# A gated four-layer network on one core: another order in the first step, one spread sum per pair of weight halves, and a last pair finished tile by tile

## The chip, the core and the metric

The kernel runs on one core of one Trainium2 chip. The core has a matrix engine (PE, with its weight loads PEld), a vector engine (DVE), an activation engine (ACT), GpSimd (POOL) and a queue engine that issues transfers (SP). Each engine works through its own instructions in order, and waits on semaphores for the others. The metric is the device time of one execution in microseconds (us). Three runs of the kernel before took 2388.67, 2389.55 and 2390.37 us, median 2389.55.

## The reference

`x` has shape (64, 16, 8, 1024). Four layers follow each other, all of this form (weights, bias and threshold of their own):

```python
def _gn(v, G=32, eps=1e-5):                      # group normalisation without scale and shift
    g = v.reshape(B_, H_, W_, G, C_ // G)
    m = jnp.mean(g, axis=(1, 2, 4), keepdims=True)
    s = jnp.var(g, axis=(1, 2, 4), keepdims=True)
    return ((g - m) / jnp.sqrt(s + eps)).reshape(v.shape)

def _conv_ref(coeffs, W, b, threshold):
    gate = jax.nn.sigmoid(jnp.einsum('bcnd,ed->bcne', coeffs, W) + b)
    gated = coeffs * gate
    return jnp.where(jnp.abs(gated) < threshold, 0.0, gated)

x = x + _conv_ref(_gn(x), W, b, threshold)       # four times
```

So each layer is a product of 8192 rows of 1024 values by a 1024 x 1024 matrix, with a normalisation ahead of it and a gate, a threshold and a residual sum behind it.

## The kernel before

**Steps.** Channels lie on the 128 partitions. A step takes 8 samples, that is two blocks of 512 rows; a layer has 8 steps and the kernel 32. In a step the input forms four quarters: B11, B21 (first block, channels 0 to 511 and 512 to 1023) and B12, B22 (second block). A quarter is loaded as two "pairs", each of two 128-channel chunks by 512 rows.

**Products in split precision.** Each float32 operand is held as two float16 parts, n_hi and n_lo for the input, w_hi and w_lo for the weights, and a product is three passes: n_hi by w_hi, n_hi by w_lo, n_lo by w_hi, each of four matmuls of 128x128 by 128x512. A "tile" is these twelve matmuls into one PSUM bank. Steps 1 to 31 use a Strassen form: seven phases of four tiles instead of eight. The seven phases need sums of weight quarters, which POOL forms (`combine`), and sums of input quarters (T1 to T4). Step 0 has eight plain phases of four tiles (`FIRST_PHASES`), with phases 0 and 1 accumulating into the same banks, and so 2 and 3, 4 and 5, 6 and 7; the weight sums are formed beside it.

**Weights.** A 1024 x 1024 matrix is handled in four pieces e = 0 to 3, each of two halves. ACT sums the absolute values of a half (`sum_piece`, L708, one 128x1024 pass and one accumulator readout for each half). PE spreads the sums over all partitions with a product by an identity matrix (`spread_sums`, L546). DVE takes the larger of the spread values as a bound and makes a power-of-two scale of it (`scale_weights`, L896 to L910). Then ACT writes w_hi (`high_weights`, L728) and DVE w_lo (`low_weights`, L924), in up to five parts for each e. For layer 0 the halves land in `t_a`, `t_b`, `u_sum` and `v_sum`, and all of this is done in step 0. The pieces of layers 1 to 3 are prepared one after the other in every second step before their layer; `spread_sums` is issued by PE between tiles.

**Inputs.** For each pair DVE takes statistics (`statistics`, L843), and for two pairs at a time a transpose and an aggregate; POOL makes coefficients (`coefficients`, L1016 to L1024); DVE spreads them (`spread_coef`, L862). ACT normalises (L660, eight 128x128 instructions for a pair); in step 0 DVE normalises every second pair (L874). ACT then casts to n_hi (`first_high_part` L683, later `high_part` L677), and n_lo is a difference formed by POOL or DVE (`first_low_part` L882 and L1045, `low_part` L888 and L1039).

**Behind the product.** For one pair of output tiles ("post"): DVE adds saved products (L790), ACT applies the sigmoid to the two tiles (L642), DVE multiplies by the normalised input (`gating`, L825), ACT takes absolute values (L650), DVE applies the threshold (`keep`, L832), POOL issues a transfer that adds x from memory into the result (`add`, L1033), and SP stores it when that has landed (`store_sum`, L454). The ring of results, `gated`, has four places.

**What sets the order.** Each engine's order is written out by hand for the opening of step 0. From there a table gives each operation a slot; a step has 14 slots, and every engine walks the slots in order. `FIRST_HIGH_WEIGHT_SLOT` and `FIRST_LOW_WEIGHT_SLOT` hold the slots of layer 0's later weight parts, `FIRST_PREP` those of piece (1, 0), the first of layer 1, which is prepared within step 0. The bank that its spread sum goes to is used by phase 6 of step 0, so PE waits there for DVE's bound:

```python
if (i, e) == (6, 0):
    pe.wait_ge(w_max_ready, prep_index(1, 0) + 1)
```

Of the kernel before, what the change touches and what calls it, by code (L numbers as in the profile page):

```python
# [20 lines left out]
W_SUM_LIMIT = 8192.0  # L21
# [31 lines left out]
FIRST_LOW_ON_DVE = {(B11, 0): 1, (B11, 1): 2, (B21, 0): 3}  # L53
FIRST_LOW_ON_POOL = {(B21, 1): 1, (B12, 0): 2, (B12, 1): 3, (B22, 0): 4, (B22, 1): 5}
# [37 lines left out]
SUM_WEIGHT_SLOT = [3, 4]  # L92
# [6 lines left out]
FIRST_PREP = {"load": [-SLOTS], "sum": [1, 2], "scale": [8], "combine": [13, 14, 15, 18], "high": [12, 14, 17, 21],  # L99
              "low": [13, 15, 19, 22], "store": [14, 16, 20, 23]}  # L100
PREP = {"load": [LOAD_WEIGHT_SLOT], "sum": SUM_WEIGHT_SLOT, "scale": [SCALE_WEIGHT_SLOT], "combine": COMBINE_SLOT,
# [4 lines left out]
                          (3, 4): 10, (3, 2): 11, (2, 3): 13, (3, 3): 13}  # L106
FIRST_LOW_WEIGHT_SLOT = {(0, 2): 4, (0, 3): 6, (1, 2): 7, (1, 3): 7, (0, 4): 8, (1, 4): 8, (2, 2): 11, (2, 4): 12,
                         (3, 4): 12, (3, 2): 13, (2, 3): 14, (3, 3): 14}
# [7 lines left out]
def build(nc, x_dram, w_dram, b_dram, thr_dram, w_split, out_dram):  # L116
# [6 lines left out]
    with ExitStack() as ctx:  # L123
# [20 lines left out]
        split_hi = sb("split_hi", [P, 2, QUARTER * P], F16)  # L144
        split_lo = sb("split_lo", [P, 2, QUARTER * P], F16)
# [12 lines left out]
        w_sum = sb("w_sum", [P, QUARTER, 2], F32)  # L158
# [21 lines left out]
        summed = [sem(f"summed{r}") for r in range(GATED_RING)]  # L180

# [28 lines left out]
        w_combined = sem("w_combined")  # L210
        w_hi_ready = sem("w_hi_ready")
# [97 lines left out]
        def low_count(step, phase, pair):  # L309
# [3 lines left out]
            first = len(FIRST_LOW_ON_POOL if on_pool else FIRST_LOW_ON_DVE)  # L313
            return first + len(order) * (step - 1) + order.index((phase, pair)) + 1
# [4 lines left out]
        def wait_first_low(engine, quarter, pair):  # L319
            if (quarter, pair) in FIRST_LOW_ON_POOL:  # L320
                engine.wait_ge(lo_pool, FIRST_LOW_ON_POOL[quarter, pair])
            else:
                engine.wait_ge(lo_dve, FIRST_LOW_ON_DVE[quarter, pair])

# [14 lines left out]
        def post_of(slot):  # L339
# [80 lines left out]
        def weights_done(layer, e, part):  # L420

            if layer > 0:
                return len(FIRST_PARTS) + 4 * (prep_index(layer, e) - QUARTER) + part + 1
# [8 lines left out]
        def _(sp):  # L432
# [66 lines left out]
            for slot in range(-SLOTS, SLOTS * steps + 5):  # L499
# [16 lines left out]

        @block.tensor
        def _(pe):
            passes = [(w, n, k) for w, n in ((w_hi, n_hi), (w_lo, n_hi), (w_hi, n_lo)) for k in range(QUARTER)]

            def tile(step, phase, e):
# [3 lines left out]
                for w, n, k in passes:  # L525
# [5 lines left out]
                    if step == 1 and k == 0 and w is w_hi and n is n_hi and phase in (S2_T2, S1_T1, S3_T3, S4_B22):  # L531
                        pe.wait_ge(w_lo_ready, weights_done(0, e, {S2_T2: 2, S4_B22: 2, S3_T3: 3, S1_T1: 4}[phase]))
# [649 lines left out]
```

## Time and profile before

| | |
|---|---|
| median of three runs | 2389.55 us |
| the profiled execution | 2388.63 us, span 2387.0 us |
| PE busy | 2347.9 us (98%), 10864 matmuls |
| DVE, ACT, POOL busy | 1963.4 (82%), 1975.5 (83%), 1858.4 us (78%) |
| mean granted clock of PE | 0.995 |
| chain that ended last | PE 94% |

Times in all views are us from the span's start. "Busy" of PE is modelled, since matmuls are pipelined: four matmuls that follow each other at 0.86 us are shown as 1.03 us. PE is busy without a break from 140 to 2360 us, so what is not matmul time lies in the first 130 us and behind the last matmul. A granted clock of 1.0 is the upper of its two levels, 2.4 GHz; 0.5 is the lower, 1.2 GHz.

### The profile page before, as it was taken

To read this page: it belongs to the slowest core of one execution; us is meant where nothing else is said; L and a number is where in the kernel's file an instruction comes from. 1 tells how busy PE (TensorE), PEld (TensorE's weight loads), DVE (VectorE), ACT (ScalarE), POOL (GpSimd) and SP (SyncE) were. 2 spreads that over 40 slices of the span, in tenths; PEclk is the share of its full clock that TensorE was granted. 3 is DMA by queue.
4 is the path that set the end of the run, shared out by engine and by line. 5 is a ranking of instruction groups with operands and counts; after the bars stand their busy time and mean duration, and the time that the engine had idled before them with its cause. 6 is when DMAs were issued, how large, how long until landed. Compare 5 with 4: busy or idle time off the path is not lost.

```text
span 2387.0 us, 32807 instructions
## 1 busy us (share of the span) xinstructions
PE 2347.9 (98%) x10864; PEld 1067.4 (45%) x10864; DVE 1963.4 (82%) x2681; ACT 1975.5 (83%) x3422; POOL 1858.4 (78%) x1401
## 2 busy tenths in 40 slices
PE   6999999999999999999999999999999999999997
PEld 3444444444444444444444444444444444444443
DVE  8887888888888888888879888888887787777764
ACT  7988988889788889888898888898887887887863
POOL 3888878888788887878878787887878877777763
PEclk9999999999999999999999999999999999999999
DMA  5667776679877688676997766777797776666755
GB/s 212 172 177 202 196 206 177 184 190 257 263 200 192 165 219 212 181 204 160 291 250 182 217 165 184 209 201 192 189 262 202 206 174 179 162 153 179 185 115 133
DMA packets 244203, 465.66 MB, mean 195 GB/s; under 512 B 16448, under 2 KB 37952, under 8 KB 244032
## 3 DMA queue, kind: packets, MB, share of 16 engines
q1 hardware_dynamic: 174400, 329.32, 39.4%
q0 software_dynamic: 69632, 134.23, 33.9%
q8 instruction: 86, 1.41, 0.2%
q14 instruction: 85, 0.70, 0.1%
HBM read 307.25 MB, written 156.24 MB: 194 GB/s over the span
## 4 chain that ended last, share of the span: by engine, by line
PE 94%; DVE 3%; POOL 1%; issue 1%; ACT 0%; DMA 0%; POOLq 0%; SPq 0%; ACTq 0%; DVEq 0%
PE banks L535 94%; DVE w_lo L924 1%; DVE stats L843 1%; DVE n L874 0%; DMA xs<-x_t 0%; PE banks L546 0%; DVE gated L825 0%; ACT banks L650 0%; DVE gated L832 0%; POOL gated L1033 0%; DVE n_lo L882 0%; DVE n_lo L888 0%; POOL n_lo L1045 0%; POOL coef_turned L1020 0%; DVE group_stats L854 0%
## 5 line engine op out<-in xcount | busy, mean ns | idle before, releaser
L535 PE MATMUL banks<-n_lo,w_hi 128*128 128x512 f16 x3472 | 891.3, 379 | 0.4 <-POOL n_lo L1039 0.4
L535 PE MATMUL banks<-n_hi,w_hi 128*128 128x512 f16 x3472 | 891.1, 379 | 0.0
L535 PE MATMUL banks<-n_hi,w_lo 128*128 128x512 f16 x3472 | 890.8, 379 | 0.0
L660 ACT ACTIVATE n<-xs,coef 128x128 f32<-128x128 f32 x2016 | 836.4, 499 | 4.7 <-DVE coef L862 4.7
L642 ACT ACTIVATE banks<-banks,bias,z_scale 128x512 f32<-128x512 f32 x512 | 361.5, 742 | 288.7 <-DVE banks L790 284.4
L535 PEld LDWEIGHTS banks<-n_lo,w_hi 128*128 128x128 f16 x3472 | 339.6, 98 | 410.3 <-POOL n_lo L1039 0.8
L535 PEld LDWEIGHTS banks<-n_hi,w_lo 128*128 128x128 f16 x3472 | 339.7, 98 | 409.5
L535 PEld LDWEIGHTS banks<-n_hi,w_hi 128*128 128x128 f16 x3472 | 339.8, 98 | 407.3
L832 DVE SCALAR_TENSOR_TENSOR gated<-banks,threshold,gated 128x1024 f32<-128x1024 f32 x256 | 328.4, 1283 | 112.3 <-ACT banks L650 108.9
L1033 POOL DMA_DIRECT2D gated<-out_t x192 | 235.5, 1226 | 224.6 <-DVE gated L832 222.0
L843 DVE BATCH_NORM_STATS2 stats<-xs 128x6 f32<-128x256 f32 x1024 | 353.9, 414 | 10.9 <-DMA xs<-x_t 5.8
L1039 POOL TENSOR_TENSOR n_lo<-t_b,n_hi 128x1024 f16<-128x1024 f32 x124 | 281.6, 2271 | 66.0 <-ACT n_hi L677 66.0
L650 ACT ACTIVATE banks<-gated 128x1024 f32<-128x1024 f32 x256 | 260.8, 1019 | 83.9 <-DVE gated L825 83.9
L825 DVE SCALAR_TENSOR_TENSOR gated<-banks,n 128x1024 f32<-128x1024 f32 x256 | 307.9, 1203 | 25.5 <-ACT banks L642 15.1
L1039 POOL TENSOR_TENSOR n_lo<-n,n_hi 128x1024 f16<-128x1024 f32 x93 | 249.6, 2684 | 0.0
L1039 POOL TENSOR_TENSOR n_lo<-t_a,n_hi 128x1024 f16<-128x1024 f32 x93 | 221.4, 2380 | 0.0
L790 DVE TENSOR_TENSOR banks<-u_sum,banks 128x1024 f32<-128x1024 f32 x124 | 151.6, 1222 | 73.6 <-PE banks L535 73.4
L677 ACT ACTIVATE n_hi<-n 128x1024 f16<-128x1024 f32 x186 | 195.3, 1051 | 2.7 <-PE banks L535 2.7
L790 DVE TENSOR_TENSOR u_sum<-u_sum,banks 128x1024 f32<-128x1024 f32 x124 | 150.3, 1212 | 36.3 <-PE banks L535 36.3
L790 DVE TENSOR_TENSOR v_sum<-u_sum,banks 128x1024 f32<-128x1024 f32 x62 | 75.6, 1220 | 125.5 <-PE banks L535 125.5
L888 DVE TENSOR_TENSOR n_lo<-n,n_hi 128x1024 f16<-128x1024 f32 x93 | 171.3, 1842 | 0.0
L1077 POOL TENSOR_TENSOR t_b<-n,t_b 128x1024 f32<-128x1024 f32 x62 | 160.2, 2584 | 14.0 <-DVE split_lo L924 14.0
(96 smaller groups left out, 1962.8 us busy)
## 6 DMA issues: line engine op xcount, KB each, us to landing
out_t<-gated SPq DMA_DIRECT2D x256, 512.0 KB, 6.0
xs<-out_t SPq DMA_DIRECT2D x192, 512.0 KB, 6.1
gated<-out_t POOLq DMA_DIRECT2D x192, 512.0 KB, 7.2
xs<-x_t SPq DMA_DIRECT2D x64, 512.0 KB, 5.8
gated<-x_t POOLq DMA_DIRECT2D x64, 512.0 KB, 7.3
landed<-w_t SPq DMA_DIRECT2D x24, 512.0 KB, 4.6
w_split<-split_hi SPq DMA_DIRECT2D x84, 128.0 KB, 4.7
w_split<-split_lo SPq DMA_DIRECT2D x84, 128.0 KB, 3.6
```

The source lines that it names most:

```text
L535: last = nc.tensor.matmul(banks[:, bank(step, phase, e // 2).start + e % 2, :], w[:, phase, e, k * P:(k + 1) * P], n[:, quarter, k, :], st ...
L642: last = nc.scalar.activation(z, z, ACT.Sigmoid, bias=bias[:, layer, QUARTER * half + e:QUARTER * half + e + 1], scale=z_scale[:, layer, e ...
L650: nc.scalar.activation(z_of(step, post), gated[:, n % GATED_RING, :, :], ACT.Abs).then_inc(magnitudes, 1)
L660: last = nc.scalar.activation(of_sample(to, s), of_sample(src, s), ACT.Identity, scale=coef[:, b % 2, 0, col:col + 1], bias=coef[:, b % 2, ...
L677: nc.scalar.activation(n_hi[:, q % N_RING, 2 * pair:2 * pair + 2, :], src, ACT.Copy).then_inc(hi_ready, 1)
L790: nc.vector.tensor_tensor(product if to is None else to[:, rows, :], saved[:, rows, :], product, ALU.add).then_inc(ready, 1)
L825: nc.vector.scalar_tensor_tensor(out=gated[:, n % GATED_RING, :, :], in0=z_of(step, post), scalar=1.0 / X_SCALE, in1=normed(post_quarter(p ...
L832: nc.vector.scalar_tensor_tensor(out=gated[:, n % GATED_RING, :, :], in0=z_of(step, post), scalar=threshold[:, layer:layer + 1], in1=gated ...
L843: last = nc.vector.bn_stats(stats[:, :, col:col + 2].rearrange("p v s -> p s v"), half)
L888: nc.vector.tensor_tensor(n_lo[:, q, rows, :], low_source(step, phase, pair), n_hi[:, q, rows, :], ALU.subtract).then_inc(lo_dve, 1)
L1033: nc.gpsimd.dma_start(gated[:, r, :, :], src[blk + c, chunk:chunk + 2].rearrange("a p n -> p a n"), accum_op=ALU.add).then_inc(summed[r], 16)
L1039: nc.gpsimd.tensor_tensor(n_lo[:, q, rows, :], low_source(step, phase, pair), n_hi[:, q, rows, :], ALU.subtract).then_inc(lo_pool, 1)
```

## The change

It has three parts.

1. **Step 0.** SP loads the first two pairs of x ahead of all weights. The normalising is dealt out by half pairs (`FIRST_NORM_ON_ACT`, `FIRST_NORM_ON_DVE`) rather than whole pairs; all eight low parts of step 0 are POOL's, where DVE had three. ACT and DVE have another order in the opening. Parts (3, 2), (3, 4) and (3, 3) of the weights go to slots 15 to 18, from 10 to 14. The bound of piece (1, 0) is at slot 7 instead of 8, and its spread sum is ahead of tile (5, 2) instead of (5, 0). Layers 1 to 3 and layer 0 count their weight parts on separate semaphores.
2. **Spread sums.** `sum_weights` sums both halves of a piece in one 128x2048 pass, and the spread is one product instead of two. The bound is now of the sum of both halves, with `W_SUM_LIMIT` twice as large.
3. **The end.** The last pair of the last step (C21, second pair) is finished by single tiles: sum, sigmoid, gating, magnitude and threshold of tiles 0 and 1 follow each other. For the last two pairs x is loaded into the ring of inputs earlier in the last step, and added by POOL (the pair before the last, and tile 0) and DVE (tile 1) instead of by a transfer; the last two tiles are stored one by one.

The core of the diff:

```diff
-W_SUM_LIMIT = 8192.0
+W_SUM_LIMIT = 16384.0
-FIRST_LOW_ON_DVE = {(B11, 0): 1, (B11, 1): 2, (B21, 0): 3}
-FIRST_LOW_ON_POOL = {(B21, 1): 1, (B12, 0): 2, (B12, 1): 3, (B22, 0): 4, (B22, 1): 5}
+FIRST_NORM_ON_ACT = [(1, 0), (3, 1), (2, 0), (4, 0), (4, 1), (6, 0), (6, 1), (7, 0)]
+FIRST_NORM_ON_DVE = [(0, 0), (0, 1), (1, 1), (2, 1), (3, 0), (5, 0), (5, 1), (7, 1)]
...
-FIRST_PREP = {"load": [-SLOTS], "sum": [1, 2], "scale": [8], "combine": [13, 14, 15, 18], "high": [12, 14, 17, 21],
+FIRST_PREP = {"load": [-SLOTS], "sum": [1], "scale": [7], "combine": [13, 14, 15, 18], "high": [12, 14, 17, 21],
...
 FIRST_LOW_WEIGHT_SLOT = {(0, 2): 4, (0, 3): 6, (1, 2): 7, (1, 3): 7, (0, 4): 8, (1, 4): 8, (2, 2): 11, (2, 4): 12,
-                         (3, 4): 12, (3, 2): 13, (2, 3): 14, (3, 3): 14}
+                         (2, 3): 14, (3, 2): 16, (3, 4): 17, (3, 3): 18}
...
+            load_x(0, 0)
+            load_x(0, 1)
             for e in range(2):
-                load_x(0, e)
                 load_piece(0, e, 0)
                 load_piece(0, e, 1)
...
-                pe.wait_ge(w_summed, 2 * n + 2)
-                for h in range(2):
-                    last = nc.tensor.matmul(spread_bank(layer, e)[:, h * P:(h + 1) * P],
-                                            w_sum[:, e, h:h + 1].to_broadcast([P, P]), identity[:],
-                                            start=True, stop=True)
-                last.then_inc(w_spread, 1)
+                pe.wait_ge(w_summed, n + 1)
+                nc.tensor.matmul(spread_bank(layer, e)[:, 0:P], w_sum[:, e:e + 1].to_broadcast([P, P]), identity[:],
+                                 start=True, stop=True).then_inc(w_spread, 1)
...
-                    if (i, e) == (5, 0):
+                    if (i, e) == (5, 2):
                         pe.wait_ge(kept, nth(0, C21) + 1)
                         spread_sums(1, 0)
...
-            def sum_piece(layer, e, h):
+            def sum_weights(layer, e):
...
-                nc.scalar.activation(dump if layer == 0 else dump[:], landing(layer, e, h), ACT.Abs,
-                                     accum_out=w_sum[:, e, h:h + 1]).then_inc(w_summed, 1)
+                nc.scalar.activation(dump, pieces, ACT.Abs, accum_out=w_sum[:, e:e + 1]).then_inc(w_summed, 1)
...
+            def load_last_x(pair):
...
+            def store_last_tile(i):
+                sp.wait_ge(last_tiles[i], 1)
...
+                sp.dma_start(out_dram[blk + c, chunk + i], gated[:, last_ring, i, :]).then_inc(stored[last_ring], 16)
...
+            for i in range(2):
+                last_gate(i)
+            for i in range(2):
+                last_magnitude(i)
...
-                if r == 0 and step > 1:
+                if r == 0 and 1 < step < steps:
                     sum_c21(step - 1, 1)
+                if slot == SLOTS * steps:
+                    last_sum(0)
...
+            last_sum(1)
+            for i in range(2):
+                last_gating(i)
+            for i in range(2):
+                last_keep(i)
+
+            dve.wait_ge(last_kept, 2)
+            dve.wait_ge(x_loaded[last_x(1)], 16 * ((8 * steps + 1) // X_RING + 1))
+            nc.vector.tensor_tensor(gated[:, last_ring, 1, :], gated[:, last_ring, 1, :], xs[:, last_x(1), 1, :],
+                                    ALU.add).then_inc(last_tiles[1], 1)
...
+                if (step, post) == (LAST, C21):
+                    pool.wait_ge(x_loaded[last_x(0)], 16 * (8 * steps // X_RING + 1))
+                    nc.gpsimd.tensor_tensor(gated[:, r, :, :], gated[:, r, :, :], xs[:, last_x(0), :, :], ALU.add)\
+                        .then_inc(last_added, 1)
+                    return
...
             coefficients(0)
+            first_low_part(B11, 0)
+            first_low_part(B11, 1)
             coefficients(1)
+            first_low_part(B21, 0)
             first_low_part(B21, 1)
...
+            pool.wait_ge(last_kept, 1)
+            pool.wait_ge(x_loaded[last_x(1)], 16 * ((8 * steps + 1) // X_RING + 1))
+            nc.gpsimd.tensor_tensor(gated[:, last_ring, 0, :], gated[:, last_ring, 0, :], xs[:, last_x(1), 0, :],
+                                    ALU.add).then_inc(last_tiles[0], 1)
```

**ACT in the opening of step 0.** Here the halves of pieces 0 to 3 are `t_a`, `t_b`, `u_sum` and `v_sum`, and `n11` and `n21` are the quarters B11 and B21. Before:

```order
L708 ACTIVATE w_hi,w_sum<-t_a 128x2x512
L708 ACTIVATE w_lo,w_sum<-t_a 128x2x512
L708 ACTIVATE w_hi,w_sum<-t_b 128x2x512
L708 ACTIVATE w_lo,w_sum<-t_b 128x2x512
L728 ACTIVATE w_hi<-t_a,w_scale 128x2x512
L660 ACTIVATE n11<-xs,coef 128x128 x8
L683 ACTIVATE n_hi<-n11 128x1024 x2
L728 ACTIVATE w_hi<-t_b,w_scale 128x2x512
```

With the change the same place reads:

```order
L764 ACTIVATE w_hi,w_sum<-t_a 128x4x512
L711 ACTIVATE n11<-xs,coef 128x128 x4
L764 ACTIVATE w_hi,w_sum<-t_b 128x4x512
L734 ACTIVATE n_hi<-n11 128x1024 x2
L764 ACTIVATE w_hi,w_sum<-u_sum 128x4x512
L783 ACTIVATE w_hi<-t_a,w_scale 128x2x512
L764 ACTIVATE w_hi,w_sum<-v_sum 128x4x512
L783 ACTIVATE w_hi<-t_b,w_scale 128x2x512
```

The casts of B11 (`n_hi<-n11`) and four of the eight normalising instructions now stand ahead of the first w_hi, and so does the sum of the third piece; the sum of the fourth stands right behind that first w_hi, ahead of the second one.

**DVE in the second half of step 0**, around the bound of piece (1, 0). `n21` in the first row is the gating of the second C21 pair. Before:

```order
L825 SCALAR_TENSOR_TENSOR gated<-banks,n21 128x1024
L832 SCALAR_TENSOR_TENSOR gated<-banks,threshold,gated 128x1024
L924 SCALAR_TENSOR_TENSOR w_lo<-t_b,w_scale,w_hi 128x2x512
L924 SCALAR_TENSOR_TENSOR w_lo<-t_b,w_scale,w_hi 128x512
L843 BN_STATS stats<-xs 128x2x3 x4
L849 STREAM_TRANSPOSE stats_turned<-stats 128x96
L854 BN_AGGR group_stats<-stats_turned 128x2
L896 TENSOR_REDUCE w_max<-banks 128x1
```

With the change:

```order
L903 SCALAR_TENSOR_TENSOR gated<-banks,n21 128x1024
L910 SCALAR_TENSOR_TENSOR gated<-banks,threshold,gated 128x1024
L971 TENSOR_REDUCE w_max<-banks 128x1
L974 TENSOR_SCALAR w_max<-w_max 128x1
L977 RECIPROCAL w_inv<-w_max 128x1
```

The reduction `w_max<-banks` (L896, then L971) moved ahead of two low weight parts, four statistics, a transpose and an aggregate.

**DVE at the end of the program**, from the threshold of the second C12 pair on. Before:

```order
L832 SCALAR_TENSOR_TENSOR gated<-banks,threshold,gated 128x1024
L825 SCALAR_TENSOR_TENSOR gated<-banks,n21 128x1024
L790 TENSOR_TENSOR banks<-u_sum,banks 128x1024
L832 SCALAR_TENSOR_TENSOR gated<-banks,threshold,gated 128x1024
L825 SCALAR_TENSOR_TENSOR gated<-banks,n21 128x1024
L832 SCALAR_TENSOR_TENSOR gated<-banks,threshold,gated 128x1024
```

With the change:

```order
L910 SCALAR_TENSOR_TENSOR gated<-banks,threshold,gated 128x1024
L903 SCALAR_TENSOR_TENSOR gated<-banks,n21 128x1024
L882 TENSOR_TENSOR banks<-u_sum,banks 128x512
L910 SCALAR_TENSOR_TENSOR gated<-banks,threshold,gated 128x1024
L882 TENSOR_TENSOR banks<-u_sum,banks 128x512
L887 SCALAR_TENSOR_TENSOR gated<-banks,n21 128x512 x2
L893 SCALAR_TENSOR_TENSOR gated<-banks,threshold,gated 128x512 x2
L1097 TENSOR_TENSOR gated<-gated,xs 128x512
```

The sum of the last pair is two of half the size, one ahead of the threshold of the pair before it and one behind; gating and threshold of the last pair are two each, and an addition of x follows.

## Rows read from the trace of the kernel before

**Rows 1.** The page: its span, and its row of result stores.

```profile
span 2387.0 us, 32807 instructions
...
out_t<-gated SPq DMA_DIRECT2D x256, 512.0 KB, 6.0
```

**Rows 2.** Windows: from:to, length, busy us (count) by engine, granted clock, DMA share, GB/s.

```profile
400.00:2000.00 1600.00, 1600.00 (x7433) 728.22 (x7431) 1350.86 (x1810) 1358.62 (x2365) 1287.35 (x963) 1.00 0.77 205
```

**Rows 3.** Timeline, PE, opening: start, us, engine, line, operation, tiles, count [idle before].

```profile
17.89 1.98 PE L563 MATMUL banks<-n_hi,w_hi 128*128 128x512 f16 x4 [4.04 <-ACT n_hi L683]
...
31.16 1.89 PE L563 MATMUL banks<-n_hi,w_lo 128*128 128x512 f16 x4 [2.96 <-DVE w_lo L924]
...
38.38 1.03 PE L563 MATMUL banks<-n_hi,w_hi 128*128 128x512 f16 x4
```

**Rows 4.** Timeline, PE, from phase 5 of step 0 to step 1.

```profile
79.82 0.61 PE L546 MATMUL banks<-identity,w_sum 128*128 128x128 f32 x4
80.27 1.03 PE L563 MATMUL banks<-n_hi,w_hi 128*128 128x512 f16 x4
...
93.78 1.02 PE L563 MATMUL banks<-n_hi,w_hi 128*128 128x512 f16 x4 [3.00 <-issue]
...
98.92 1.03 PE L563 MATMUL banks<-n_hi,w_lo 128*128 128x512 f16 x4
...
129.23 0.60 PE L535 MATMUL banks<-n_lo,w_hi 128*128 128x512 f16 x2 [0.36 <-POOL n_lo L1039]
```

**Rows 5.** Timeline, ACT, step 0.

```profile
6.23 1.06 ACT L708 ACTIVATE w_hi<-t_a 128x1024 f16<-128x1024 f32 x1 [3.24 <-DMA t_a<-w_t]
...
10.15 1.06 ACT L708 ACTIVATE w_hi<-t_b 128x1024 f16<-128x1024 f32 x1 [1.49 <-DMA t_b<-w_t]
...
12.40 0.19 ACT L708 ACTIVATION_READ_ACCUMULATOR w_lo<-t_b 128x1 f32 x1
12.49 1.13 ACT L728 ACTIVATE w_hi<-t_a,w_scale 128x1024 f16<-128x1024 f32 x1
13.53 3.22 ACT L660 ACTIVATE n<-xs,coef 128x128 f32<-128x128 f32 x8
16.78 2.00 ACT L683 ACTIVATE n_hi<-n 128x1024 f16<-128x1024 f32 x2
...
73.39 0.71 ACT L728 ACTIVATE w_hi<-t_a,w_scale 128x512 f16<-128x512 f32 x1
```

**Rows 6.** Timeline, POOL and DVE, steps 0 and 1.

```profile
79.17 2.14 POOL L1045 TENSOR_TENSOR n_lo<-n,n_hi 128x1024 f16<-128x1024 f32 x1
...
93.32 0.36 DVE L896 TENSOR_REDUCE w_max<-banks 128x1 f32<-128x256 f32 x1
...
127.04 2.13 POOL L1039 TENSOR_TENSOR n_lo<-n,n_hi 128x1024 f16<-128x1024 f32 x1
```

**Rows 7.** Timeline, the end: PE, DVE, ACT, POOL and SP.

```profile
2367.53 1.22 DVE L825 SCALAR_TENSOR_TENSOR gated<-banks,n 128x1024 f32<-128x1024 f32 x1 [0.30 <-ACT banks L642]
...
2368.78 1.03 ACT L650 ACTIVATE banks<-gated 128x1024 f32<-128x1024 f32 x1 [1.29 <-DVE gated L825]
2368.86 1.03 PE L535 MATMUL banks<-n_lo,w_hi 128*128 128x512 f16 x4
...
2371.13 1.28 DVE L832 SCALAR_TENSOR_TENSOR gated<-banks,threshold,gated 128x1024 f32<-128x1024 f32 x1
2371.26 1.42 ACT L642 ACTIVATE banks<-banks,bias,z_scale 128x512 f32<-128x512 f32 x2 [1.45 <-DVE banks L790]
...
2376.81 1.20 POOL L1033 DMA_DIRECT2D gated<-out_t  x1 [2.90 <-DVE gated L832]
...
2383.59 0.37 SPq L454 DMA_DIRECT2D out_t<-gated  x1
```

**Rows 8.** Timeline, POOL, two weight sums of the same size, the first beside DVE.

```profile
44.32 4.64 POOL L1087 TENSOR_TENSOR t_a<-t_a 128x512 f32<-128x512 f32 x1 [1.74 <-DVE w_lo L924]
49.04 1.27 POOL L1091 TENSOR_TENSOR t_a<-t_a 128x512 f32<-128x512 f32 x1
```

More of the change, by code:

```diff
@@ L180, in build @@
         summed = [sem(f"summed{r}") for r in range(GATED_RING)]
+        last_added = sem("last_added")
+        last_products_added = sem("last_products_added")
+        last_gates = sem("last_gates")
+        last_gated = sem("last_gated")
+        last_magnitudes = sem("last_magnitudes")
+        last_kept = sem("last_kept")
+        last_tiles = [sem(f"last_tile{i}") for i in range(2)]
         stats_ready = sem("stats_ready")
@@ L262, in wait_normed @@
             if step > 0:
-                engine.wait_ge(normed_act, 8 + 16 * (step - 1) + 2 * j + 2)
-            elif j % 2 == 0:
-                engine.wait_ge(normed_act, j + 2)
-            else:
-                engine.wait_ge(normed_dve, j + 1)
+                engine.wait_ge(normed_act, len(FIRST_NORM_ON_ACT) + 16 * (step - 1) + 2 * j + 2)
+            else:
+                on_act, on_dve = ([order.index((j, c)) + 1 for c in range(2) if (j, c) in order]
+                                  for order in (FIRST_NORM_ON_ACT, FIRST_NORM_ON_DVE))
+                if on_act:
+                    engine.wait_ge(normed_act, max(on_act))
+                if on_dve:
+                    engine.wait_ge(normed_dve, max(on_dve))
         def bank(step, phase, pair):
@@ L312, in low_count @@
             order = [q for q in itertools.product(range(PHASES), range(2)) if (q in LOW_ON_POOL) == on_pool]
-            first = len(FIRST_LOW_ON_POOL if on_pool else FIRST_LOW_ON_DVE)
-            return first + len(order) * (step - 1) + order.index((phase, pair)) + 1
+            return (8 if on_pool else 0) + len(order) * (step - 1) + order.index((phase, pair)) + 1
         def wait_low(engine, step, phase, pair):
@@ L319, in wait_first_low @@
         def wait_first_low(engine, quarter, pair):
[L320 to L323, printed above, removed]
+            engine.wait_ge(lo_pool, first_split_pair(quarter, pair))
         def low_source(step, phase, pair):
@@ L345, in post_of, with last_x @@
                 step, r = step - 1, SLOTS
-            if step < 1 or step >= steps or r not in POST_SLOT:
+            if step < 1 or step >= steps or r not in POST_SLOT or (step, POST_SLOT[r]) == LAST_PAIR:
                 return None
             return step, POST_SLOT[r]
+        LAST = steps - 1
+        LAST_PAIR = (LAST, C21 + 1)
+        last_ring = (POSTS * steps - 1) % GATED_RING
+        def last_x(pair):
+            return (8 * steps + pair) % X_RING
         def norms_of(slot):
@@ L422, in weights_done @@
             if layer > 0:
[L423 removed]
+                return 4 * (prep_index(layer, e) - QUARTER) + part + 1
             return FIRST_PARTS.index((e, part)) + 1
@@ L954, in _ @@
             aggregate(2)
-            first_low_part(B21, 0)
+            low_weights(0, 0, 1)
+            spread_coef(2)
+            normalise(5, 0)
+            normalise(5, 1)
             statistics(0, 6)
```

210 lines of the change are left out of this document (129 added, 81 removed).

## The prediction

> **What bounds the kernel now.** I read the windows first: from 400 to 2000 us PE is busy for all of 1600 us at the full clock [rows 2]. There a change of the other engines can win nothing, and only work taken from PE itself counts. Then the timeline of PE alone, in the opening and behind the last matmul, for its waits. There are three. In the opening PE starts its first tile at 17.89, waits again for w_lo, and begins phase 1 of step 0 at 38.38, though four tiles need only 4 x 2.59 = 10.4 us at the pace of 0.863 us for four matmuls [rows 3]. At phase 6 it stands for 3.0 us until 93.78, and needs 5.14 us for the next 16 matmuls, until 98.92, where 3.45 would do: a loss of 1.69 at the lower clock [rows 4]. The reduction that releases it ran from 93.32 to 93.68 [rows 6]. Last comes the end: PE is done at 2368.86 + 1.03 = 2369.89, the span at 2387.0, so 17.1 us are one chain without PE [rows 1, 7]. Between the two stretches only spread sums interrupt the tiles; four small matmuls cost 80.27 - 79.82 = 0.45 us [rows 4].
>
> **Opening, up to phase 1.** Transfers land one after the other: the second at 6.2, the fifth at 10.15, so 1.3 us apart [rows 5]. With both x pairs first, piece 0 is whole as the fourth, at 8.9. The sum over 2048 columns is not in this trace. Two passes of 1.06 with two readouts of 0.19 bound it above at 2.5, one such pass below at 1.25; 512 columns more cost 1.13 - 0.71 = 0.42, so 1.06 + 0.84 + 0.19 = 2.1, which I take [rows 5]. ACT then runs: sum 8.9 to 11.0, half a pair normalised (half of 3.22) to 12.6, second sum to 14.7, the casts of B11 (2.00) to 16.7, third sum to 18.8, first w_hi (1.13) to 19.9 [rows 5]. PE starts there, 2.0 later than the 17.89 of before. Its first pass takes 1.7 at the lower clock; then it waits for the fourth sum at 22.0 and its spread; two more passes at the lower clock end near 26.0, and three tiles at the full clock near 33.8. w_lo comes in time: DVE has the second to fourth low parts ready about one tile ahead of PE, as each w_hi now follows its scale directly. So phase 1 begins at 33.8 instead of 38.38, 4.6 earlier; at the lower clock for one tile more it is 2.0. The moves of the three low parts to POOL cost nothing there, as POOL is idle until then but for coefficients; B21's second part is due when PE is in its last pass of the first tile of phase 1, near 36, and POOL ends it near 35.
>
> **Opening, what is late next.** In phase 5 PE reads the second half of n_lo of B22 in its first tile, at 80.27 + 2 x 0.863 + 0.43 = 82.4 before, and POOL had it at 79.17 + 2.14 = 81.3, only 1.1 ahead [rows 4, 6]. PE would now be there at 82.4 - 0.45 (the spread sum moves behind tile 1) - 4.6 = 77.4. POOL's part hangs on the slots of ACT and DVE, which start when normalising is over. ACT has three half pairs to do at that point instead of two, 1.6 more; DVE has one pair less in two halves and a low part more, and both sums of piece (1, 0) become one of 2.1 instead of two of 1.25. I take 80.3, nearer to the old row; bounds are 77.4 (as much earlier as PE) and 82.9 (1.6 later). So PE waits 80.3 - 77.4 = 2.9 us, like the two waits of 3.0 before. Such a wait cost 1.69 at phase 6, and in phase 0, where 20 matmuls from 31.16 to 38.38 took 7.22 instead of 4.32, it cost 2.9 [rows 3, 4]; I take 2.3. Phase 6 then starts at 80.3 + 0.43 + 7.77 + 0.22 + 2.3 = 91.0, with no wait of its own: the bound stands ahead of two low parts and the statistics now, near 87. Before, it started in effect at 93.78 + 1.69 = 95.5. Gain 4.5. The next gate is POOL's low part in step 1, ended at 127.04 + 2.13 = 129.17, for which PE waited 0.36 [rows 4, 6]. It has to come 4.1 earlier too. Three w_hi and three w_lo of the fourth piece leave the slots ahead of it, some 2.4 us on either engine, and its chain starts earlier with DVE's bound. I leave 0.1 for a remaining wait: **opening 4.4**, bounds -2.5 (this part not earlier at all: only the 0.36 goes, and a wait of some 4 us costs the 2.9 at the lower clock) and 9.6 (no wait anywhere: 4.6 + 3.0 + 1.69 + 0.36).
>
> **Spread sums.** Eleven of the later twelve still lie between tiles, each half as long: 11 x 0.225 = **2.5**; bounds 0 (the cost is the switch and not the count) and 5.0. ACT's pass in one piece is 2.1 at once but 0.4 less in sum. In the steps with slack [rows 2] that hides; if not, see the last rival.
>
> **The end.** From PE's last matmul at 2369.9, by rows 7 with half sizes priced as 0.58 of the whole (0.71 to 1.13 in 5 is 0.63; a fixed part stays): DVE's gating of the pair before ends at 2368.75, then the first half sum, hidden; threshold of that pair behind ACT's magnitude, 2369.84 to 2371.12; second half sum to 2371.8; sigmoid (half of 1.42) to 2372.5; gating of tile 1 to 2373.3, its magnitude to 2373.9, its threshold behind tile 0's to 2374.7. POOL adds tile 0 from 2374.05, 1.27 for 512 columns [rows 8], to 2375.3. DVE's addition reads two tiles of the same memory: beside DVE's low weights POOL's sum took 4.64 instead of 1.27 [rows 8], so I let it wait for POOL: 2375.3 to 2376.0. Without the wait it is 0.6 less.
>
> The Trainium skill, SBUF — State Buffer, "Who interferes with whom", says that a DVE instruction with two SBUF inputs and a GpSimd instruction that reads SBUF exclude each other for the whole instruction. By that rule, with which the 4.64 agrees, the end comes out as just worked; by overlap, 0.6 earlier.
>
> SP stores the last tile at 2376.1; the last store of before took 2387.0 - 2383.59 = 3.4 to the end of the span [rows 1, 7], which gives 2379.5. The tile is half as large, but two whole stores lie close ahead of it. **End 7.5 less**; bounds 4.0 (a store takes the 6.0 of the page's row [rows 1] and 0.9 to the end) and 8.8. The issue and landing of one adding transfer, 2376.81 to 2383.59 [rows 7], is what goes; the two loads of x that replace two of them lie in the last step, where SP has no other loads.
>
> **Sum.** 4.4 + 2.5 + 7.5 = 14.4. The profiled execution took 2388.63, which gives 2374.2; it lies 0.9 under the median of the runs, so I say 2375.0 for a median.
>
> **Rivals.**
> B: the low part in step 1 is as late as before, since POOL's other work is unchanged. Speaks for it: POOL ended it only after PE wanted it already [rows 4, 6]. Against: fewer weight parts ahead. Opening 0.4: 2379.0; up to 2381.9 where the clock falls on that wait.
> C: POOL's parts come as much earlier as PE, and no wait is left. For: DVE loses a normalised pair and three low parts. Against: ACT has more to do ahead of its slots. Opening 9.6: 2369.8.
> D, slower than before: ACT's sum in one piece stands in front of a cast, the low part behind it comes late, and PE waits in each of the twelve steps that prepare a piece. If all 2.1 us fall on PE's path, 12 x 2.1 = 25.2: 2375.0 + 25.2 = 2400. It decides from 1.2 us for each of the twelve (14.4 / 12). For: PE's margin in step 1 was negative [rows 4]. Against: PE never waits between 400 and 2000 [rows 2], and ACT has 0.4 less to do for each piece.
> That the change doesn't do what it says is possible at the end alone: the last tile's store could queue behind two whole ones, which is the bound of 4.0 above: 2378.5.
>
> **How the numbers follow.** My forecast has 0.63, B 0.17, C 0.14, D 0.06. The forecast's own range is 2371 to 2379 (end 4.0 to 8.8, opening 2 to 6). The range that holds 8 in 10 takes in B and C with some room: 2369.5 to 2382.0. Under 0.2% (4.8 us) a measurement can't be told from no change. Slower by more is D alone, 0.06; within it is the upper edge of B with a long end, 0.02; faster 0.92.
>
> **What would show it.** Right: the first tile at about 20 and phase 1 at 33 to 35; one wait of 2 to 4 us in phase 5 on POOL's n_lo, followed by the lower clock, and none at phase 6; a wait under 1 us, or none, in phase 1 of step 1; spread sums of two matmuls in 0.22; 9 to 10 us from the last matmul to the span's end. Wrong: PE idle on ACT's or POOL's account beyond 140 us; a wait in step 1 of over 2 us; an end of over 13 us.

## The result, and the profile after

The changed kernel takes 2383.08 us (median of 11 runs, 2382.65 to 2383.90), the kernel before 2388.81 (11 runs, 2387.70 to 2390.78): ratio 0.9975, interval 0.9967 to 0.9982. It is 5.7 us faster where 14.4 were forecast, and lies outside the predicted range of 2369.5 to 2382.0. The profiled execution took 2382.65 with a span of 2380.9. The timeline of PE after, and one row of its page:

```profile
20.39 1.87 PE L605 MATMUL banks<-n_hi,w_hi 128*128 128x512 f16 x4 [0.33 <-ACT w_hi L783]
...
32.86 1.03 PE L605 MATMUL banks<-n_hi,w_hi 128*128 128x512 f16 x4
...
53.99 1.04 PE L605 MATMUL banks<-n_hi,w_lo 128*128 128x512 f16 x4 [1.50 <-DVE w_lo L999]
...
81.52 0.61 PE L605 MATMUL banks<-n_lo,w_hi 128*128 128x512 f16 x2 [2.75 <-POOL n_lo L1141]
...
86.24 0.38 PE L588 MATMUL banks<-identity,w_sum 128*128 128x128 f32 x2
...
112.36 1.03 PE L578 MATMUL banks<-n_hi,w_hi 128*128 128x512 f16 x4
...
128.83 1.04 PE L578 MATMUL banks<-n_hi,w_hi 128*128 128x512 f16 x4 [0.77 <-DVE gated L910]
...
139.88 0.94 PE L578 MATMUL banks<-n_lo,w_hi 128*128 128x512 f16 x2 [3.52 <-POOL n_lo L1135]
...
144.59 1.03 PE L578 MATMUL banks<-n_hi,w_hi 128*128 128x512 f16 x4
...
163.92 0.61 PE L578 MATMUL banks<-n_lo,w_hi 128*128 128x512 f16 x2 [1.47 <-POOL n_lo L1135]
164.36 1.03 PE L578 MATMUL banks<-n_hi,w_hi 128*128 128x512 f16 x4
```

```profile
L578 PE MATMUL banks<-n_lo,w_hi 128*128 128x512 f16 x3472 | 891.7, 379 | 5.0 <-POOL n_lo L1135 5.0
```

The tiles that answer to 112.36 and 164.36, in the kernel before:

```profile
116.19 1.03 PE L535 MATMUL banks<-n_hi,w_hi 128*128 128x512 f16 x4
...
160.75 1.03 PE L535 MATMUL banks<-n_hi,w_hi 128*128 128x512 f16 x4
```

So PE begins step 1 at 112.36, 3.8 us ahead of before, and is 3.6 behind it seventeen tiles later. In between stand waits of 0.77, 3.52 and 1.47, and the lower clock behind the second: 14 matmuls from 139.88 to 144.59 take 4.71 where 14 x 0.216 = 3.02 would do (the granted clock from 140 to 160 us is 0.91). Before had one wait of 0.36 there [rows 4]. From 180 to 2000 us PE is busy without a break in both. By terms:

| term | forecast | measured |
|---|---|---|
| opening with step 1 | 4.4 | -3.6 (160.75 - 164.36) |
| eleven spread sums | 2.5 | 2.4 (3.6 behind at 164.36, 1.2 behind at the last matmul, 2371.05 to 2369.89) |
| end | 7.5 | 7.3 (17.1 us behind the last matmul before, 9.85 after) |

The end of the changed kernel, all engines, answers to [rows 7]:

```profile
2370.02 1.03 PE L578 MATMUL banks<-n_lo,w_hi 128*128 128x512 f16 x4
...
2371.01 1.28 DVE L910 SCALAR_TENSOR_TENSOR gated<-banks,threshold,gated 128x1024 f32<-128x1024 f32 x1 [0.49 <-ACT banks L690]
2372.20 0.69 DVE L882 TENSOR_TENSOR banks<-u_sum,banks 128x512 f32<-128x512 f32 x1
...
2375.14 1.26 POOL L1250 TENSOR_TENSOR gated<-gated,xs 128x512 f32<-128x512 f32 x1 [0.42 <-DVE gated L893]
2375.85 1.10 DVE L1097 TENSOR_TENSOR gated<-gated,xs 128x512 f32<-128x512 f32 x1
2376.43 1.13 SPq L480 DMA_DIRECT2D out_t<-gated  x2
```

DVE's last addition begins at 2375.85, beside POOL's, and ends at 2376.95, 0.55 behind it. It takes 1.10 where the half sum at 2372.20, of the same size, takes 0.69. That fits an addition that waits for POOL's, as the forecast had it.

**Where step 1 loses its time.** POOL and DVE of the changed kernel, by the timeline:

```profile
48.05 4.70 DVE L955 TENSOR_SCALAR n<-xs,coef 128x128 f32<-128x128 f32 x4
...
52.66 1.27 DVE L999 SCALAR_TENSOR_TENSOR w_lo<-v_sum,w_scale,w_hi 128x1024 f16<-128x1024 f32 x1
...
57.48 1.16 DVE L903 SCALAR_TENSOR_TENSOR gated<-banks,n 128x1024 f32<-128x1024 f32 x1
...
79.33 2.13 POOL L1141 TENSOR_TENSOR n_lo<-n,n_hi 128x1024 f16<-128x1024 f32 x1
...
115.12 1.22 DVE L903 SCALAR_TENSOR_TENSOR gated<-banks,n 128x1024 f32<-128x1024 f32 x1
...
120.92 1.70 POOL L1187 TENSOR_TENSOR landed<-landed 128x512 f32<-128x512 f32 x1
121.14 4.12 DVE L999 SCALAR_TENSOR_TENSOR w_lo<-u_sum,w_scale,w_hi 128x512 f16<-128x512 f32 x1
122.31 2.39 POOL L1135 TENSOR_TENSOR n_lo<-n,n_hi 128x1024 f16<-128x1024 f32 x1
125.18 1.21 DVE L903 SCALAR_TENSOR_TENSOR gated<-banks,n 128x1024 f32<-128x1024 f32 x1
129.07 1.20 POOL L1129 DMA_DIRECT2D gated<-x_t  x1 [4.37 <-DVE gated L910]
...
146.72 4.35 DVE L999 SCALAR_TENSOR_TENSOR w_lo<-v_sum,w_scale,w_hi 128x512 f16<-128x512 f32 x1
150.99 1.21 DVE L903 SCALAR_TENSOR_TENSOR gated<-banks,n 128x1024 f32<-128x1024 f32 x1
...
154.88 1.20 POOL L1129 DMA_DIRECT2D gated<-x_t  x1 [4.37 <-DVE gated L910]
```

And the kernel before at the same work:

```profile
57.31 1.16 DVE L825 SCALAR_TENSOR_TENSOR gated<-banks,n 128x1024 f32<-128x1024 f32 x1
...
118.22 1.22 DVE L825 SCALAR_TENSOR_TENSOR gated<-banks,n 128x1024 f32<-128x1024 f32 x1
...
124.25 0.74 DVE L924 SCALAR_TENSOR_TENSOR w_lo<-u_sum,w_scale,w_hi 128x512 f16<-128x512 f32 x1
...
125.57 1.21 DVE L825 SCALAR_TENSOR_TENSOR gated<-banks,n 128x1024 f32<-128x1024 f32 x1
125.81 1.27 POOL L1091 TENSOR_TENSOR landed<-landed 128x512 f32<-128x512 f32 x1 [1.38 <-DVE w_lo L924]
```

Two things are to be seen. DVE's first gating stands at 57.48 and 57.31: ACT, DVE and POOL enter the slots of step 0 when they did before, and only PE is early. And in step 1 DVE's w_lo takes 4.12 instead of 0.74, since POOL's sum and low part follow each other without a gap beside it (version five below takes just this away). Before, POOL stood 1.38 us for DVE's w_lo: one semaphore counted the low parts of all layers, so that the second sum of piece (1, 0) waited for all of layer 0's, and so, by the same count, did its fourth. The change counts the layers apart, and both waits for layer 0 are gone. DVE's gating then comes only 0.4 earlier than before although the gating ahead of it was 3.1 earlier (115.12 for 118.22), POOL idles 4.37 behind it, and PE's low parts are late.

### The profile page after: what moved, and what is told of

It is laid out like the page before. It is cut to its first block, busy times and chain, and to the rows that moved or that the text cites. A ratio compares the mean times of both kernels' runs of the same rounds, so it can differ in the third digit from the quotient of the medians.

```text
span 2380.9 us, 32706 instructions
## 1 busy us (share of the span) xinstructions
PE 2342.7 (98%) x10832; PEld 1062.8 (45%) x10832; DVE 1960.8 (82%) x2682; ACT 1972.5 (83%) x3391; POOL 1862.3 (78%) x1404
## 4 chain that ended last, share of the span: by engine, by line
PE 92%; DVE 3%; POOL 1%; issue 1%; DMA 1%; ACT 1%; SPq 0%; DVEq 0%; ACTq 0%; POOLq 0%
PE banks L578 92%; PE banks L605 1%; DVE w_lo L999 1%; DMA u_sum<-w_t 0%; POOL n_lo L1141 0%; DVE stats L921 0%; DVE n L955 0%; DVE n_lo L963 0%; DVE gated L903 0%; DMA out_t<-gated 0%; DMA gated<-out_t 0%; ACT banks L690 0%; DVE gated L910 0%; DVE banks L848 0%; POOL n_lo L1135 0%
```

## The experiments

The kernel before took medians of 2388.6 to 2389.1 in the sets of runs below. Theory A: the opening costs, because the slots of ACT, DVE and POOL do not start earlier. Its rivals: B, POOL's or ACT's own work sets step 1; C, part of the end's gain belongs elsewhere; F, the forecast's, PE keeps what it wins. W, formed after the first four runs: the lost wait is the cause; P: the moved weight parts are. Theory D is the forecast's rival D. The expectations of the single runs use A, B and C anew, and say what each stands for there. "Version two" and the like is the kernel of that experiment.

**One: the end alone.** The edit is part 3 of the change, on the kernel before.

> The kernel before with the change's third part alone (the last pair finished tile by tile). Theory A (the gain of the changed kernel is made at the end and by the spread sums, and its first step is slower than that of before): 7.3 us less than before, about 2381.5; from PE's last matmul to the span's end 9.5 to 10.5 us instead of 17.1, PE's last matmul where before has it (2369.9). Rival C (a part of the end's gain in the changed kernel belongs to the opening or the sums): the gain here is under 6 us.

Measured: 2382.27 (2381.34 to 2383.38), ratio 0.9972 [0.9961, 0.9983], 6.5 less; 9.5 us behind the last matmul. In its profile PE waits 2.05 at 129.19 and runs at the lower clock there (0.91 from 120 to 140), where the profile of before had it at 94; its last matmul ends 1.7 later. So the end gives 7.6 (17.1 to 9.5), of which the profiled run lost 1.7 in the opening. The total of 6.5 is close to the 6 under which C would hold; it is the 7.6 that speaks against C.

**Two: end and spread sums, the first step in the old order.**

> The kernel before with the end and the single spread sums, its first step in the old order (the sums of layer 0 in one pass each, too; no other edit in step 0). Theory A: 7.3 + 2.5 = 9.8 us less than before, about 2379, and so some 4 us faster than the whole change. Rival C (spread sums give nothing, the first step gives nothing either): 2381 to 2382, about the changed kernel's 2383. Rival D of the prediction (ACT's sum in one piece makes low parts late): above 2383.

Measured: 2379.53 (2378.58 to 2380.08), ratio 0.9959 [0.9945, 0.9974], 9.2 less than before and 3.6 less than the whole change. So the new first step costs 3.6. D, which had more than 2383 here, falls.

**Three: the three weight parts back.**

```diff
-(2, 3): 13, (3, 2): 15, (3, 4): 16, (3, 3): 17}
+(3, 4): 10, (3, 2): 11, (2, 3): 13, (3, 3): 13}      # FIRST_LOW_WEIGHT_SLOT likewise
```

> The changed kernel with the three weight parts (3, 2), (3, 4) and (3, 3) in the slots of before (10 to 13 and 12 to 14 instead of 15 to 18). Theory A (these parts make DVE and POOL late in step 1: DVE's w_lo took 4.35 us at 146.72 beside POOL's sums, and POOL stood 4.37 us behind it): PE's wait of 1.47 us at 163.92 is gone, the wait of 3.52 at 139.88 shrinks to 2 to 3, and the total falls by 2 to 4 us to about 2380. Theory B (the chain of ACT, DVE and POOL is full in steps 0 and 1 wherever these parts stand): the waits move to phase 6 or 7 of step 0 or phase 0 of step 1 and the total stays at 2383 within 1.

Measured: 2381.98 (2381.36 to 2384.26), ratio 0.9972 [0.9962, 0.9982]: 1.1 less than the changed kernel by the medians, with runs that overlap. The waits are now 2.73 at 127.74, 1.54 at 132.47 and 2.01 at 142.00. A had 2380 and missed. The stretch had only moved: DVE's w_lo at 124.12 took 4.12.

**Four: POOL kept away from normalise(7, 1).** The two sums leave their slots and stand ahead of POOL's fourth coefficients:

```diff
             coefficients(2)
+            pool.wait_ge(normed_dve, 7)
+            combine(0, 0, 0)
+            combine(0, 0, 1)
             coefficients(3)
+            pool.wait_ge(first_lo_ready, weights_done(0, 3, 1))
```

> The changed kernel with POOL's first two weight sums of layer 0 put ahead of its fourth coefficients, and its low part of B12 held until DVE's last low part of the opening, so that DVE's normalise(7, 1) meets no POOL instruction (it took 4.70 us for four instructions at 48.05, where four took 1.1 at 26.83). Theory A (the slots of ACT, DVE and POOL start at 57.5 in both kernels because of this stretch): four normalisings in 1.1, the statistics behind them start near 50.5 instead of 53.86, DVE's first gating at 55.6 (ACT's sigmoid ends there) instead of 57.48, the wait at 53.99 is gone, the wait of 2.75 in phase 5 falls to about 1, and POOL's late low part of step 1 comes 2 to 3.5 earlier; total 2 to 3.5 us less, about 2380. Theory B (POOL's own work in steps 0 and 1 sets the time): POOL's parts of phase 5 and step 1 come as late as in the changed kernel and the total stays at 2383 within 1.

Measured: 2381.84 (2381.35 to 2382.23), ratio 0.9971 [0.9959, 0.9982], 1.2 less, where A had 2 to 3.5 and B under 1. The four instructions took 1.12 and the statistics started at 50.78, but the wait in phase 5 became 3.20 where A had about 1. The gain stopped at ACT:

```profile
48.55 4.85 ACT L711 ACTIVATE n<-xs,coef 128x128 f32<-128x128 f32 x12 [4.24 <-DVE coef L944]
53.42 1.28 ACT L682 ACT_TABLE_LOAD   x1
54.72 1.42 ACT L682 ACTIVATE banks<-banks,bias,z_scale 128x512 f32<-128x512 f32 x2
```

ACT stood 4.24 for the coefficients and then had three half pairs to do; so the place to start is ahead of 48, not behind it.

**Five: the wait given back, on the changed kernel.**

```diff
                     pool.wait_ge(w_combined, done_before(layer, e, 1))
+                    if (layer, e) == (1, 0):
+                        pool.wait_ge(first_lo_ready, weights_done(0, 2, 3))
```

> The changed kernel with one wait given back: POOL's second sum of piece (1, 0) waits for layer 0's low part (2, 3) of the same slot, as it did in effect before, where one semaphore counted the parts of all layers (POOL stood 1.38 us there at 125.81, on DVE's w_lo). Theory W (with the semaphores apart POOL runs its sum and its low part back to back from 120.92 to 124.7, and DVE's w_lo, which needs the same memory, takes 4.12 instead of 0.74, so that DVE's gating at 125.18 is where before had it, 125.57, in spite of a start 3.1 earlier): w_lo 0.7 to 1.2, gating near 122, the wait of 0.77 at 128.83 gone, the wait of 3.52 at 139.88 down to under 1.5; total 2 to 3.5 less than the changed kernel, about 2380. Theory P (the moved parts alone make step 1 late): the waits stay within 1 us and the total at 2383 within 1.

Measured: 2379.46 (2379.23 to 2379.84), ratio 0.9961 [0.9946, 0.9975]: 3.6 less, with no work removed. Its timeline:

```profile
121.19 0.74 DVE L999 SCALAR_TENSOR_TENSOR w_lo<-u_sum,w_scale,w_hi 128x512 f16<-128x512 f32 x1
121.85 1.21 DVE L903 SCALAR_TENSOR_TENSOR gated<-banks,n 128x1024 f32<-128x1024 f32 x1
122.08 1.27 POOL L1189 TENSOR_TENSOR landed<-landed 128x512 f32<-128x512 f32 x1 [0.71 <-issue]
...
136.55 0.60 PE L578 MATMUL banks<-n_lo,w_hi 128*128 128x512 f16 x2 [0.53 <-POOL n_lo L1135]
...
143.39 4.34 DVE L999 SCALAR_TENSOR_TENSOR w_lo<-v_sum,w_scale,w_hi 128x512 f16<-128x512 f32 x1
```

POOL gives 0.71, DVE wins 3.4, and PE's wait of 3.52 becomes 0.53. P, which had 2383 within 1, falls for this order. One stretch of the same kind is left, at 143.39.

**Six: both, the parts back and the wait.**

> The changed kernel with the three weight parts in the slots of before and that wait given back (for all twenty parts of layer 0, as before had it). Theory W: ACT, DVE and POOL go as in the kernel before from slot 0 on; DVE's w_lo at 124.2 takes 0.74 instead of the 4.12 that the version with the parts alone shows; PE waits once more in phase 1 of step 0's last products and once about 4 us for POOL's low part that ends at 129.2, and no more behind it; total as the version with end and spread sums alone, 2379.5, so 3.5 less than the changed kernel. Theory P (parts alone decide): no further gain over the version with the parts moved back, 2382.

Measured: 2381.72 (2380.57 to 2382.59), ratio 0.9969 [0.9957, 0.9980]. W's rows came as expected (w_lo 0.74 twice, POOL's low part ending at 129.22), but not its total of 2379.5; 2382 is what P had:

```profile
114.69 0.61 PE L578 MATMUL banks<-n_lo,w_hi 128*128 128x512 f16 x2 [1.52 <-POOL n_lo L1135]
129.27 1.03 PE L578 MATMUL banks<-n_lo,w_hi 128*128 128x512 f16 x2 [4.05 <-POOL n_lo L1135]
```

PE goes on at 129.27 as the kernel before did at 129.23 [rows 4], but at the lower clock: 1.03 for the two matmuls that took 0.60, and a granted clock of 0.83 from 120 to 140 against 1.00 in version two. Its last matmul starts at 2369.39, that of version two at 2366.80. With POOL's part at a fixed time, PE's early arrival is a longer wait and then a slower restart. So P's number came by another way than P's: with the wait given back, the kernel with the parts in slots 15 to 18 (version five, 2379.46) is 2.3 faster than this one with the parts in their old slots.

**Seven: the table load ahead.**

```diff
+            act.wait_ge(constants, 4)
+            nc.scalar.activation(w_parts[:, 1, 0, 0:1], eps[:], ACT.Abs)
             sum_weights(0, 0)
```

> The changed kernel with one activation of a single column ahead of ACT's first sum, so that ACT's table load (8.66 to 9.94, behind the wait for the first piece) is done while ACT is idle. Theory A (PE's start is not what sets the end; the slots of ACT, DVE and POOL do, and these hang on DVE's opening): the first tile starts at 19.1 instead of 20.39, phase 1 at 31.6 instead of 32.86, and all of it is waited away by phase 5 or step 1: total 2383 within 0.5. Theory F (the forecast's: what PE wins in the opening it keeps): 1.3 less, 2381.8.

Measured: 2382.34 (2381.90 to 2384.10), ratio 0.9973 [0.9962, 0.9983]; the first tile at 19.59, 0.8 earlier where 1.3 were expected. The runs overlap with those of the changed kernel; between 0 and 0.8 this run does not decide.

**Eight: DVE's order at 36 to 50 us.**

```diff
             low_weights(0, 0, 1)
+            statistics(0, 6)
+            statistics(0, 7)
+            aggregate(3)
             spread_coef(2)
...
-            spread_coef(3)
-            normalise(7, 1)
             low_weights(0, 3, 1)
+            spread_coef(3)
+            normalise(7, 1)
```

and POOL's first slot waits for `normed_dve` of all of them.

> The changed kernel with another order on DVE at 36 to 50 us: the statistics of the last two pairs ahead of the third spreading of coefficients (where DVE stood 1.41 us), the last low part ahead of normalise(7, 1), and POOL's first slot held until that is done. Theory A: DVE reaches the statistics of step 1 near 48 instead of 53.86, ACT ends its normalising near 51 instead of 52.9, and the slots of ACT, DVE and POOL start some 2 us earlier (ACT's first sigmoid at 52.2 instead of 54.19); the wait of 2.75 in phase 5 falls to about 1, the lates of step 1 come 2 earlier, and the total falls by 2 to 3 us to 2380.5. Theory B (POOL's work in step 1 sets the time): 2383 within 1.

Measured: 2380.30 (2380.00 to 2381.43), ratio 0.9965 [0.9952, 0.9978], 2.8 less than the change. The wait at 54 is gone, that of phase 5 is 1.37, and POOL's late part of step 1 releases PE at 136.97 instead of 139.88. Step 1's waits of 3.52 and 1.46 are all the same there, only 2.9 earlier, and one of 1.20 at 121.85 is new: what A said of the total holds, but the slots are not what makes the waits of step 1.

**Nine to eleven: put together.** Nine adds to version five the same wait ahead of POOL's fourth sum of piece (1, 0), `pool.wait_ge(first_lo_ready, len(FIRST_PARTS))`. Ten is nine with the order of eight. Eleven is ten with the table load of seven and, in POOL's `low_part`, `wait_low(pool, 1, A11_B11, 0)` for B11 of step 1.

> The version with one wait given back (2379.5), and one more of the same kind: POOL's fourth sum of piece (1, 0) waits for the last low part of layer 0, (3, 3), which took DVE 4.34 us at 143.39 beside POOL's sums of 143.17 to 147.2. Theory W: w_lo 0.74 there, DVE's gating near 144.1 instead of 147.66, the waits of 1.20 at 151.31 and of 1.78 at 160.60 gone; total 2.5 to 3 less, 2376.5 to 2377. Theory S (POOL is held up by about 1 us itself, and the late low part of 160.6 hangs on POOL's own chain): the wait at 151.31 gone, that at 160.60 stays, total within 1 of 2379.5.

> Both waits and DVE's other order in the opening together. Theory A with W: the waits at 54 and in phase 1 of step 0 are gone, that in phase 5 falls to 1.4 with no fall of the clock, those of step 1 stay under 1; total 2379.5 - 3 (second wait) - 2.5 (opening) = 2374, near the prediction's 2375. Theory B (POOL's chain in step 1 has no more to give): 2376.5 to 2377, as without the other order.

> As the one before, with ACT's early table load and a third wait (POOL's low part of B11's second half in step 1 behind DVE's of the first half, which took 4.55 at 107.98 beside POOL's two instructions). PE starts 1.3 earlier; what is bound by ACT, DVE and POOL does not. Theory A: the table load gives 0.5 or less, the third wait brings DVE's gating of 115.12 no earlier than ACT's sigmoid allows, together 0.5 to 1.5 less than the version before: 2373. Theory F (PE keeps what it wins in the opening): 1.3 from the table alone.

Measured: nine 2376.19 (2375.97 to 2376.61), ratio 0.9946 [0.9930, 0.9963]; ten 2373.45 (2373.36 to 2373.87), 0.9935 [0.9920, 0.9950]; eleven 2371.66 (2371.51 to 2372.64), 0.9928 [0.9913, 0.9943]. That is 3.3 from five to nine, 2.7 from nine to ten and 1.8 from ten to eleven. The 1.8 is more than the 0.5 to 1.5 that A gave it, and how it divides between its two edits was not tried. In nine the stretched w_lo is back at 0.74 and both waits behind it are gone, as W has it and S not (the wait at 125.37 is 1.88 instead of 0.42):

```profile
143.29 0.74 DVE L999 SCALAR_TENSOR_TENSOR w_lo<-v_sum,w_scale,w_hi 128x512 f16<-128x512 f32 x1
143.95 1.21 DVE L903 SCALAR_TENSOR_TENSOR gated<-banks,n 128x1024 f32<-128x1024 f32 x1
...
157.60 1.03 PE L578 MATMUL banks<-n_hi,w_hi 128*128 128x512 f16 x4
```

The last row is the tile that before had at 160.75 and the changed kernel at 164.36. So in nine the opening with step 1 is 3.1 ahead of before, although DVE's first gating stands at 57.41, as late as in the changed kernel. The loss of the changed kernel is thus the two waits' for the most part; A's ground, the late slots, is worth the 2.7 to 2.8 of eight and ten besides.

All waits of PE behind its first tile in eleven:

```profile
78.08 0.60 PE L605 MATMUL banks<-n_lo,w_hi 128*128 128x512 f16 x2 [1.52 <-POOL n_lo L1145]
...
109.71 0.61 PE L578 MATMUL banks<-n_lo,w_hi 128*128 128x512 f16 x2 [0.16 <-POOL n_lo L1139]
...
120.97 0.61 PE L578 MATMUL banks<-n_lo,w_hi 128*128 128x512 f16 x2 [0.72 <-POOL n_lo L1139]
...
132.03 0.60 PE L578 MATMUL banks<-n_lo,w_hi 128*128 128x512 f16 x2 [0.53 <-POOL n_lo L1139]
```

That is 2.9 us in all against 10.3 in the changed kernel (0.30 at 35.48 and the five shown), and no window of it from 20 to 180 us has a granted clock under 1.00. Eleven beats both kernels, by 17.4 and 11.4 us.

**Twelve: the semaphores apart, in the old order.** Version two with `first_hi_ready` and `first_lo_ready` of the change and nothing else.

> The version with end and spread sums alone (first step in the old order, 2379.5), with the change's separate semaphores for the weight parts of layer 0 and nothing else. Theory W (the lost wait of POOL costs by itself, in any order of the first step): POOL runs its second sum of piece (1, 0) and its low part back to back up to 127.7, DVE's first w_lo behind 124.5 takes about 4.1 instead of 0.74, DVE's gating comes 3.4 later, PE's wait of 1.87 at 129.62 goes and two of about 2 each come behind it, on DVE's threshold and on POOL's low part; total 2381.5 to 2382, 2 to 2.5 slower. Rival N (the wait matters only where PE is early): 2379.5 within 0.5.

Measured: 2381.54 (2381.09 to 2383.57), ratio 0.9968 [0.9956, 0.9980]: 2.0 slower than version two. The w_lo at 124.94 takes 4.12, PE's 1.87 at 129.62 is gone, and 0.55 at 133.30 and 2.00 at 142.81 stand in its place. W's total is right, and the first of its two waits is smaller than it said; N falls.

## Why the prediction missed

Right, by its own steps: the first tile (20.39 for 19.9), phase 1 at 32.86 for 33.8, the wait of 2.75 in phase 5 on the part and at the place named (2.9 forecast) with the lower clock behind it, none at phase 6, the spread sums (0.22 for two matmuls, from 86.24 to 86.46) and the end within 0.3.

That the wait in phase 5 came out so near is in part luck. PE got there at 78.8 where the forecast has 77.4: it had waited 0.30 at 35.48 and 1.50 at 53.99, and the forecast had no wait there. The second is for a low part that the new order puts behind DVE's stretched normalising (52.66). POOL's part came 1.2 late as well, so two misses nearly cancel. The clock behind the wait cost 1.7 for the 2.3 taken (14 matmuls in 4.72 from 81.52 to 86.24).

The size of the first sum held too (1.91 and 0.18 for the 2.1 taken), but one row ahead of it was not foreseen: ACT's table load, done by 2.99 before, now stands behind the wait for the first piece (8.66 to 9.94).

POOL's part of phase 5 was to end at 80.3 and ended at 81.46, even 0.15 later than before. That was inside the bounds, but nothing came earlier ahead of the slots: the last coefficients are spread at 47.75 before and at 47.77 after, and POOL's instructions then stretch four of DVE's normalising instructions to 4.70.

The step that failed is the next: the first low part of step 1 was taken for the last gate, and 0.1 was left for waits there. The opening came out at -3.6 where 4.4 were forecast, below even its lower bound of -2.5. The first low part itself did come, at 124.70, 4.5 earlier than before. What DVE and POOL do behind it came late, and PE waited 0.77, 3.52 and 1.47: both marks of a wrong forecast, a wait in step 1 of over 2 us and one beyond 140. Two facts were missing. The change's separate semaphores are in no term of the forecast, that is, they were priced at nothing; they took away a wait of POOL's that had kept its sum off DVE's low part. Versions five and twelve put that at 3.6 us in the new order and 2.0 in the old. And the parts moved to slots 15 to 18 were counted as relief alone. One of them now meets POOL's fourth sum (4.35 at 146.72), which the old count would also have held back; version nine puts that at 3.3 more.

The stretch was in the forecast, but for the end alone. In step 1 it took 3.4 and 3.6 from DVE (4.12 and 4.35 less 0.74 each), and [rows 8] had shown it from POOL's side. The rule of the Trainium skill, SBUF — State Buffer, "Who interferes with whom", was likewise applied to the end only.

Rival B was nearest in place (a low part of step 1 as late as before) and its upper price, 2381.9, is what version six shows; the changed kernel is slower than that, as more than one part is late. Version nine, the changed kernel with the two waits given back and nothing else, takes 2376.19, inside the range and 1.2 above the forecast: 6.9 of the 8.1 us that the forecast missed by come back with them. Where the other 1.2 lie was not tried.

## What to carry to other kernels

A wait that a change removes, by another semaphore or another count, is an edit with a price: ask what ran while the engine stood, and whether the instruction that now starts earlier holds up the one that it used to wait for. Where two engines exclude each other, a short wait on one can give much to the other: here two waits of 0.7 us on POOL gave DVE 3.4 and 3.6 and the kernel 3.6 and 3.3. And an early start of the engine that bounds the kernel is kept only as far as the chain of the others lets it. In version six it became a wait of 4.05 us with the lower clock behind it; version eight, which has the others start earlier too, gained 2.8.

## What the runs showed of the hardware

DVE did not get its turn between two instructions of POOL that follow each other: its w_lo of 0.74 began at 121.14, POOL's sum ended between 122.31 and 122.62 and its low part at 124.70, and DVE ended at 125.26. The Trainium skill, SBUF — State Buffer, "Who interferes with whom", says that the later of the two is blocked for the whole instruction of the other; the trace agrees, and here the block ran through two. The kernel before has the same the other way round. POOL's sum of [rows 8] began at 44.32 and ended at 48.96, where 1.27 would do alone; the low parts of DVE beside it followed each other without a gap, until 47.82:

```profile
44.16 1.27 DVE L924 SCALAR_TENSOR_TENSOR w_lo<-t_b,w_scale,w_hi 128x1024 f16<-128x1024 f32 x1
45.36 1.27 DVE L924 SCALAR_TENSOR_TENSOR w_lo<-u_sum,w_scale,w_hi 128x1024 f16<-128x1024 f32 x1
46.55 1.27 DVE L924 SCALAR_TENSOR_TENSOR w_lo<-v_sum,w_scale,w_hi 128x1024 f16<-128x1024 f32 x1
```

By these durations the engine that came second got its turn, in both cases, only when the other's instructions had a gap, and not behind the first of them.

Waits of the same length at the same place were not always followed by the lower clock. Behind 2.74 to 2.75 us in phase 5 the granted clock from 80 to 100 us was 0.91 in the changed kernel and in versions three and five, and 1.00 in six, seven and nine. Nor did the length of the wait alone decide: it was 0.91 behind waits of 2.00 and 2.01 at 142 us (twelve and three), and 1.00 behind one of 3.16 in phase 6 (one). What decides it stays open.
